# First gate of a macaron block: order of statistics and logits, and the first load of x in pieces

## The chip, the cores and the metric

The kernel runs on one core of a Trainium2 chip. The metric is device time in microseconds of one execution; runs are compared on the same chip. The engines are TensorE (PE; PEld are its weight loads), VectorE (DVE), ScalarE (ACT), GpSimd (POOL) and SyncE (SP), each with an instruction stream of its own that runs in order. DMAs are issued from SP, ACT and POOL.

## The reference

A macaron block over x of 8 x 256 tokens by 512 features, float32: a mixture of experts with half weight, attention, and the same mixture again, each on a layer norm of its input and added to it.

```python
def _L0_ffn_ref(x, gate_w, expert_w):
    gate_logits = jnp.einsum('bsh,he->bse', x, gate_w)
    top_vals, top_idx = jax.lax.top_k(gate_logits, TOP_K)
    probs = jax.nn.softmax(top_vals, axis=-1)
    ...
    expert_out = jnp.einsum('bsh,eho->bseo', x, expert_w)
    out = jnp.einsum('bseo,bse->bso', expert_out, w_e)
...
x = x + 0.5 * _L0_ffn_ref(_layernorm(x), gate_w, expert_w)
x = x + _L0_attn_ref(_layernorm(x), ...)
x = x + 0.5 * _L0_ffn_ref(_layernorm(x), gate_w, expert_w)
```

There are 8 experts of 512 x 512, and each token goes to the best 2. The kernel computes the experts' products for the chosen tokens only.

## The kernel before

Tokens stand in 16 tiles of 128 rows, x resident in SBUF (`xres`). The tiles make four quarters of four (`QUARTERS`, `QT`, `GR` = 4). Stages follow one another: the first gate, the first expert stage (`ffn(0)`), attention over eight batches of two tiles (`B` = 2) with the second gate spread between its steps, and the second expert stage. Every engine's stream is written out by hand, and semaphores tie them; nothing is reordered by a scheduler. The lines below are those of the profile of the kernel before.

The change touches the first gate, where five streams work at once:

- SP loads x by quarters (L225, one semaphore `s_x[q]` each), then three attention weights and a bias. Later it stores each normalised tile to DRAM (`xn_rows`, L235), from where the expert stage gathers its rows.
- TensorE turns a tile of x (`turned`, L1085: four 128 x 128 transposes), two tiles ahead of the gate products. `products(t)` (L1107) multiplies a tile, copied back by ScalarE, with the gate weights, whose column means (L1124) have been subtracted by VectorE (L616). The products of four tiles stand by expert in one bank; ScalarE copies it out (L484), and `logits(i)` (L1115) turns it so that tokens stand in rows. `prefix(q)` (L1158 to L1162) counts the chosen tokens of a quarter, `inverse(q)` (L1171) finds the row of each place.
- ScalarE copies each turned tile out of its bank (L475), and behind that normalises the tile that is four back (`normalised`, L462) into one of four buffers, which is free when the store of four tiles ago has landed. Two half casts of expert 0's weights (`high_part`, L454) stand behind the normalisations at tiles 12 and 14.
- VectorE takes the statistics of a quarter (`scaled(q)`: four bn_stats, L603, and four bn_aggr, L606), chooses (`choose(q)`, L710 to L727: best experts and a mask) and places (`place(q)`, L741 to L791: a place for each token). `end()` writes the rows to gather (L829).
- POOL makes scale and shift of a quarter from its statistics and behind each loads two experts' weights (L356, 1 MB each). When the rows are known and all stores have landed, it gathers the first rows (L375), and the expert stage begins.

Each `prefix(q)` waits on TensorE for VectorE's mask, and `place(q)` waits on VectorE for the prefix. `inverse(q-1)` and `prefix(q)` stand in TensorE's stream behind the products of the fourth tile of the next quarter (tile 11 for quarter 1, tile 15 for quarter 2). The stream ends with `prefix(3)`, filling matmuls (`fill`, L1091) and `inverse(3)`.

Of the kernel before, what the change touches and what calls it, by code (L numbers as in the profile page):

```python
# [40 lines left out]
QUARTERS, QT = 4, T // 4  # L41
# [7 lines left out]
B = SEQ // P  # L49
# [13 lines left out]
def build(nc, x, wqk, bqk, wv, bv, wo, bo, gate_w, expert_w, out):  # L63
# [5 lines left out]
    with ExitStack() as ctx:  # L69
# [3 lines left out]
        def sem(name):  # L73
            return ctx.enter_context(nc.semaphore(name))
# [8 lines left out]
        xres = sb("xres", [P, T, D], F32)  # L83
# [15 lines left out]
        bstat = sb("bstat", [P, QT, 6], F32)  # L99
        mv = sb("mv", [P, T, 2], F32)  # L100
# [75 lines left out]
        s_x = [sem(f"s_x{q}") for q in range(QUARTERS)]  # L176
# [3 lines left out]
        def sems(stage_name, *names):  # L180
# [3 lines left out]
        G = sems("gate", "bn", "stat", "eps", "rstd", "shift", "neg", "xn")  # L184
        turn = {n: sem("turn_" + n) for n in ("tr", "xt", "mm", "by_e", "logit")}
# [7 lines left out]
        s_pair = [sem(f"s_pair{b}") for b in range(QT)]  # L193
        s_out = [sem(f"s_out{b}") for b in range(QT)]
        s_ones, s_lanes = sem("s_ones"), sem("s_lanes")
        A = {n: sem("a_" + n) for n in (
            "clean", "bn", "stat", "eps", "rstd", "shift", "nmean", "xn", "tr", "xt", "qkv", "bias", "v", "qk_hi", "qk_lo",
            "kq_tr", "kq_sb", "s", "max", "m_hi", "m_lo", "q2_tr", "q2_sb", "st", "exp", "pv", "ot_sb", "o_nat", "rec", "o",
# [22 lines left out]
        @block.sync  # L221
        def _(sp):
            x_q = x_rows.rearrange("(t p) d -> p t d", p=P)
            for q in range(QUARTERS):
                sp.dma_start(xres[:, q * QT:(q + 1) * QT, :], x_q[:, q * QT:(q + 1) * QT, :]).then_inc(s_x[q], 16)  # L225
            sp.dma_start(wqk_nat, wqk).then_inc(s_nat, 16)
            sp.dma_start(wv_nat, wv).then_inc(s_nat, 16)
            sp.dma_start(wo_nat[:, :, 0:HD], wo.rearrange("(c p) j -> p c j", p=P)).then_inc(s_nat, 16)
            sp.dma_start(wo_nat[:, :, HD:HD + 1], bo.rearrange("(c p a) -> p c a", p=P, a=1),
                         allow_slow_non_contiguous=True).then_inc(s_nat, 16)  # L230

            def gate(k):
                for t in range(T):
                    sp.wait_ge(G[k]["xn"], t + 1)
                    sp.dma_start(xn_rows[t * P:(t + 1) * P, :], stored[k][t % GR]).then_inc(G_store[k][t % GR], 16)  # L235

            def scattered(k, tiles):

                for s in range(U):
                    sp.wait_ge(F_st[k][s], 16 * len(range(s, tiles, U)))  # L240

            def load_again(n):

                e = LENT + n
                sp.dma_start(w_raw[:, e * DC * D:(e + 1) * DC * D].rearrange("p (c n) -> p c n", c=DC),
                             expert_w[e].rearrange("(c p) n -> p c n", p=P)).then_inc(s_again[n], 16)

            def load_back(k, t):
                m, _ = home(k, t)
                for j in range(TOPK):  # L250
                    sp.dma_start(back[m][j], y_rows[j * TOK + t * P:j * TOK + (t + 1) * P, :]).then_inc(s_back[m][j], 16)

            def store(t):
                sp.wait_ge(C[1]["both"], t + 1)
                sp.dma_start(out_rows[t * P:(t + 1) * P, :], xres[:, t, :]).then_inc(s_out[t % QT], 16)

            def ffn(k):
                for t in range(BACKED):
                    if t % QT == 0:
                        scattered(k, E * (t // QT) + AHEAD)  # L260
                    if t >= 2:
                        sp.wait_ge(C[k]["both"], t - 1)
                    load_back(k, t)
                    if k == 1 and t >= 2:
                        store(t - 2)
                if k == 1:
                    for t in range(BACKED - 2, BACKED):
                        store(t)

            gate(0)  # L270
            ffn(0)
            scattered(0, NT)
            for t in range(BACKED, T):
                sp.wait_ge(C[0]["both"], t)
                load_back(0, t)
            gate(1)
            sp.wait_ge(R[1]["used"], QUARTERS)
            load_again(0)
            for b in range(GR):
                sp.wait_ge(G_store[1][b], 16 * (T // GR))  # L280
            load_again(1)
            sp.wait_ge(R[1]["wexp"], 1)
            load_again(2)
            ffn(1)
            scattered(1, NT)

            y_pairs = y_rows.rearrange("(j n) d -> n j d", j=TOPK)
            for b in range(QT):
                t = BACKED + b
                sp.dma_start(fbuf[:, 2 * b:2 * b + 2, :], y_pairs[t * P:(t + 1) * P]).then_inc(s_pair[b], 16)  # L290
            for t in range(BACKED, T):
                store(t)
            for b in range(QT):
                sp.wait_ge(s_out[b], 16 * QT)
# [3 lines left out]
        def _(pool):  # L298
# [104 lines left out]
            def scales(i):  # L403

                if i:
                    pool.wait_ge(A["xn"], B * i)
                if i >= 2:
# [187 lines left out]
        def _(dve):  # L595
# [12 lines left out]
            def gate():  # L608
                choose, place, end = first_route[0:3]

                def scaled(q):
                    dve.wait_ge(s_x[q], 16)
                    stats(G[0], q * QT, QT, mv[:, q * QT:(q + 1) * QT])

                dve.wait_ge(s_gsum, 1)
                nc.vector.tensor_tensor(gate_sb, gate_sb, bank[5][:, 0:E].unsqueeze(1).broadcast_to([P, DC, E]),  # L616
                                        ALU.subtract).then_inc(s_gc, 1)
                scaled(0)
                scaled(1)
                choose(0)  # L620
                scaled(2)
                place(0)
                scaled(3)
                for q in range(1, QUARTERS):
                    choose(q)
                    place(q)
                end()
# [440 lines left out]
        def _(pe):  # L1068
# [23 lines left out]

            def gate():
                def turned(t):
                    pe.wait_ge(s_x[t // QT], 16)
                    if t >= GR:
                        pe.wait_ge(turn["xt"], t - GR + 1)
                    turn_row(bank[t % GR], xres[:, t, :]).then_inc(turn["tr"], 1)

                def products(t):  # L1100
                    i, b = t // GR, t % GR
                    pe.wait_ge(turn["xt"], t + 1)
                    if b == 0 and i:
                        pe.wait_ge(turn["by_e"], i)
                    for c in range(DC):
                        cols = slice(c * P, (c + 1) * P)
                        mm = nc.tensor.matmul(bank[4][0:E, b * P:(b + 1) * P], gate_sb[:, c, :], normed_t[b][:, cols],  # L1107
                                              start=(c == 0), stop=(c == DC - 1))
                    mm.then_inc(turn["mm"], 1)

                def logits(i):

                    pe.wait_ge(turn["by_e"], i + 1)
                    for b in range(GR):
                        mm = nc.tensor.matmul(bank[7][:, bass.ds((GR * i + b) * E, E)], by_expert[:, b * P:(b + 1) * P], ident[0:E, 0:E],  # L1115
                                              start=True, stop=True)
                    mm.then_inc(turn["logit"], 1)

                prefix, inverse = first_route
                turned(0)  # L1120
                turned(1)
                pe.wait_ge(s_gw, 16)
                for c in range(DC):
                    mm = nc.tensor.matmul(bank[5][:, 0:E], average, gate_sb[:, c, :], start=(c == 0), stop=(c == DC - 1))  # L1124
                mm.then_inc(s_gsum, 1)
                pe.wait_ge(s_const, 15)
                pe.wait_ge(s_gc, 1)
                for t in range(T):
                    i, b = t // GR, t % GR
                    if t + 2 < T:  # L1130
                        turned(t + 2)
                    products(t)
                    if b == 1 and i:
                        logits(i - 1)
                    if b == 3 and i >= 2:
                        inverse(i - 2)
                    if b == 3 and i:
                        prefix(i - 1)
                logits(T // GR - 1)
                turn_weights()  # L1140
                inverse(QUARTERS - 2)
                pe.wait_ge(s_w_hi, 1)
                fill(4, bank[3])
                prefix(QUARTERS - 1)
                fill(14, bank[3])
                inverse(QUARTERS - 1)
                fill(10, bank[3])
# [240 lines left out]
```

## Time and profile before

| | us |
|---|---|
| median of 3 runs | 531.48 |
| lowest and highest | 530.98, 534.83 |
| the profiled execution | 532.44 |
| its span, first to last instruction | 530.7 |
| TensorE busy in the span | 489.6 (92%) |
| VectorE busy | 286.1 (54%) |
| ScalarE busy | 216.9 (41%) |
| GpSimd busy | 216.6 (41%) |

The profile is of one execution. Busy shares are over all stages. In the chain of waits each step names what released the next; in a timeline row, what stands in brackets is the idle time of the engine before the row and what ended it. The timeline gives a matmul in float32 as two passes, so eight of them stand for four instructions.

### The profile page before, as it was taken

The page shows a single profiled execution, that of the slowest core. Times are in us where ns is not written, and L with a number is a line of the kernel's source. Part 1 is how long each engine was busy: PE and PEld are TensorE (multiplying, and loading weights), DVE is VectorE, ACT ScalarE, POOL GpSimd, SP SyncE. Part 2 cuts the span into 40 slices and gives each one's busy share as a digit, 9 for nine tenths or more (in the row PEclk, how much of TensorE's full clock was granted, in tenths as well). Part 3 has the DMA queues.
Part 4 walks back from the last instruction along what each step waited for, and adds up shares of the span by engine and source line. Part 5 has one row for each costly group of instructions (what it writes and reads, how often), then busy time and mean ns, then how long its engine had stood idle before and what let it go on. Part 6 is the DMA issues. An engine that isn't in the chain of part 4 may idle for free.

```text
span 530.7 us, 8748 instructions
## 1 busy us (share of the span) xinstructions
PE 489.6 (92%) x2626; PEld 359.1 (68%) x2627; DVE 286.1 (54%) x827; ACT 216.9 (41%) x384; POOL 216.6 (41%) x265
## 2 busy tenths in 40 slices
PE   4988899999999998999999999999499999999980
PEld 3656688888888886655655655455388888888860
DVE  2487796223535466565686676658527222626254
ACT  2476474333333343463474564443123333333320
POOL 6440467666767641211101100000347666767530
PEclk9997799999999999999999999999779999999996
DMA  8998145547776620110101001002655457878756
GB/s 247 362 367 342 53 131 181 170 162 237 237 244 208 197 68 37 41 40 1 61 20 41 20 21 41 20 22 80 231 185 162 164 168 238 279 275 271 238 186 237
DMA packets 36318, 83.36 MB, mean 157 GB/s; under 512 B 7003, under 2 KB 7003, under 8 KB 36288
## 3 DMA queue, kind: packets, MB, share of 16 engines
q0 software_dynamic: 14720, 45.73, 26.5%
q1 hardware_dynamic: 21040, 37.23, 20.3%
q8 instruction: 16, 0.26, 0.2%
q14 instruction: 14, 0.11, 0.1%
q10 hardware_dynamic: 528, 0.02, 0.1%
HBM read 53.59 MB, written 33.03 MB: 163 GB/s over the span
## 4 chain that ended last, share of the span: by engine, by line
PE 86%; DVE 7%; DMA 4%; issue 1%; ACT 1%; POOLq 0%; DVEq 0%; ACTq 0%; SPq 0%
PE bank L1199 14%; PE bank L1201 14%; PE bank L1200 14%; PE bank L1251 11%; PE bank L1085 10%; PE bank L1230 6%; PE bank L1325 5%; PE bank L1091 3%; PE bank L1265 2%; PE bank L1107 2%; PE bank L1224 2%; DMA fbuf<-xn_rows,row_int 2%; DVE xres L890 1%; DMA xres<-in_L_attn_x 1%; PE bank L1171 1%
## 5 line engine op out<-in xcount | busy, mean ns | idle before, releaser
L1199 PE MATMUL bank<-w_hi,rbuf 128*128 x312 | 130.8, 419 | 0.0
L864 DVE TENSOR_TENSOR rbuf<-bank,rbuf 128x512 fp32r<-128x512 f32 x78 | 53.9, 691 | 142.1 <-ACT rbuf L497 142.1
L1201 PE MATMUL bank<-w_hi,rbuf 128*128 x312 | 123.8, 397 | 0.0
L1200 PE MATMUL bank<-w_lo,rbuf 128*128 x312 | 123.4, 396 | 0.0
L375 POOL DMA_INDIRECT fbuf<-xn_rows,row_int x78 | 80.1, 1027 | 95.8 <-ACT fbuf L503 38.0
L503 ACT COPY fbuf<-bank 128x512 f32<-128x512 f32 x78 | 45.8, 587 | 159.9 <-PE bank L1201 159.9
L381 POOL DMA_INDIRECT y_rows<-fbuf,row_int x78 | 89.4, 1146 | 37.8 <-issue 20.7
L907 DVE TENSOR_REDUCE rmax<-bank 128x2 f32<-128x512 f32 x64 | 42.7, 688 | 49.0 <-PE bank L1230 48.9
L1201 PEld LDWEIGHTS bank<-w_hi,rbuf 128*128 128x128 f32 x312 | 59.2, 190 | 14.6
L1251 PE MATMUL bank<-fbuf,vaug 128*32 128x256 f32 x256 | 66.9, 385 | 0.7 <-ACT fbuf L551 0.6
L1200 PEld LDWEIGHTS bank<-w_lo,rbuf 128*128 128x128 f32 x312 | 59.2, 190 | 10.4
L1199 PEld LDWEIGHTS bank<-w_hi,rbuf 128*128 128x128 f32 x312 | 59.1, 189 | 10.5
L1085 PE MATMUL bank<-ident,fbuf 128*128 128x128 f32 x376 | 58.4, 280 | 8.2 <-DMA fbuf<-xn_rows,row_int 8.0
L1085 PEld LDWEIGHTS bank<-ident,fbuf 128*128 128x128 f32 x376 | 47.0, 143 | 23.6 <-issue 11.9
L551 ACT ACTIVATE fbuf<-bank 128x512 f32<-128x512 f32 x64 | 37.5, 599 | 51.0 <-PE bank L1230 50.5
L497 ACT CAST rbuf<-bank 128x512 fp32r<-128x512 f32 x78 | 46.1, 591 | 22.1 <-PE bank L1085 22.1
L890 DVE SCALAR_TENSOR_TENSOR xres<-fbuf,w_tok,xres 128x512 f32<-128x512 f32 x52 | 38.5, 748 | 10.3 <-DMA fbuf<-y_rows 8.4
L1251 PEld LDWEIGHTS bank<-fbuf,vaug 128*32 128x32 f32 x256 | 22.9, 109 | 22.6 <-issue 1.2
L1230 PEld LDWEIGHTS bank<-rbuf 32*128 32x128 f32 x256 | 22.3, 183 | 22.6 <-issue 13.6
L1230 PE MATMUL bank<-rbuf 32*128 32x256 f32 x256 | 35.2, 320 | 1.0 <-ACT rbuf L574 1.0
L422 POOL COPY vaug<-fbuf 128x128 f32<-128x128 f32 x8 | 2.3, 293 | 72.5 <-PE bank L1230 71.9
L1091 PE MATMUL bank<-w_hi 128*128 128x512 f32 x86 | 28.1, 473 | 0.0
(214 smaller groups left out, 540.6 us busy)
## 6 DMA issues: line engine op xcount, KB each, us to landing
fbuf<-y_rows SPq DMA_DIRECT2D x44, 256.0 KB, 4.0
w_raw<-in_L_ffn_expert_w POOLq DMA_DIRECT2D x8, 1024.0 KB, 10.3
xres<-in_L_attn_x SPq DMA_DIRECT2D x4, 1024.0 KB, 11.8
xn_rows<-fbuf SPq DMA_DIRECT2D x16, 256.0 KB, 6.9
xn_rows<-w_raw SPq DMA_DIRECT2D x16, 256.0 KB, 2.0
out<-xres SPq DMA_DIRECT2D x16, 256.0 KB, 3.7
o_t<-y_rows SPq DMA_DIRECT2D x12, 256.0 KB, 5.3
w_raw<-in_L_ffn_expert_w SPq DMA_DIRECT2D x3, 1024.0 KB, 5.7
```

The costliest lines, as they stand in the source:

```text
L375: nc.gpsimd.indirect_dma_start(out=row[g % U], out_offset=None, in_=xn_rows, in_offset=bass.IndirectOffsetOnAxis(ap=row_int[:, g:g + 1], a ...
L381: nc.gpsimd.indirect_dma_start(out=y_rows, out_offset=bass.IndirectOffsetOnAxis(ap=row_int[:, NT + g:NT + g + 1], axis=0), in_=y_out[g % U ...
L497: nc.scalar.copy(xt_hi[s], bank[s][:]).then_inc(F[k]["hi"], 1)
L503: nc.scalar.copy(y_out[s], bank[U + s][:]).then_inc(F[k]["y"], 1)
L864: nc.vector.tensor_tensor(xt_lo[s], bank[s][:], xt_hi[s].bitcast(F32), ALU.subtract).then_inc(F[k]["lo"], 1)
L1085: mm = nc.tensor.transpose(o[:, c * P:(c + 1) * P], src[:, c * P:(c + 1) * P], ident[:])
L1091: nc.tensor.matmul(o[:], w_hi[:, 0:P], w_hi[:, 0:D], start=True, stop=True)
L1199: nc.tensor.matmul(bank[U + s][:], xt_hi[s][:, cols], w_hi[:, w_cols(off, c)], start=(c == 0), stop=False)
L1200: nc.tensor.matmul(bank[U + s][:], xt_hi[s][:, cols], w_lo[:, w_cols(off, c)], start=False, stop=False)
L1201: mm = nc.tensor.matmul(bank[U + s][:], xt_lo[s][:, cols], w_hi[:, w_cols(off, c)], start=False, stop=(c == DC - 1))
L1230: mm = nc.tensor.matmul(o[:, b * SEQ:(b + 1) * SEQ], stationary[r:r + KR, s, b * P:(b + 1) * P], moving[r:r + KR, s, :], start=True, stop= ...
L1251: mm = nc.tensor.matmul(bank[2][r:r + KR, at:at + SEQ], vaug[odd][:, kb, h, :], probs[h % 2][:, kb * SEQ:(kb + 1) * SEQ], start=(kb == 0), ...
```

## The change

Three edits, all in the first gate:

- SP loads the first quarter of x as two pieces of two tiles each, the first with a semaphore of its own (`s_first`). TensorE waits for it alone to turn tiles 0 and 1. VectorE takes these tiles' bn_stats ahead of the subtraction from the gate weights.
- VectorE takes the statistics of quarter 2 ahead of the choices of quarter 0, and those of quarter 3 ahead of the placing of quarter 0.
- TensorE does `logits(i - 1)` ahead of the first products of group i instead of behind its second products; the wait that these products had for the copy of the bank is now that of the logits.

```diff
@@ sync
-            for q in range(QUARTERS):
+            for t, landed in ((0, s_first), (B, s_x[0])):
+                sp.dma_start(xres[:, t:t + B, :], x_q[:, t:t + B, :]).then_inc(landed, 16)
+            for q in range(1, QUARTERS):
@@ vector
+                dve.wait_ge(s_first, 16)
+                for b in range(B):
+                    nc.vector.bn_stats(bstat[:, b, :], tile(b)).then_inc(G[0]["bn"], 1)
                 dve.wait_ge(s_gsum, 1)
                 nc.vector.tensor_tensor(gate_sb, gate_sb, bank[5][:, 0:E].unsqueeze(1).broadcast_to([P, DC, E]),
                                         ALU.subtract).then_inc(s_gc, 1)
-                scaled(0)
+                dve.wait_ge(s_x[0], 16)
+                for b in range(B, QT):
+                    nc.vector.bn_stats(bstat[:, b, :], tile(b)).then_inc(G[0]["bn"], 1)
+                for b in range(QT):
+                    dve.wait_ge(G[0]["bn"], b + 1)
+                    nc.vector.bn_aggr(mv[:, b, :], bstat[:, b, :]).then_inc(G[0]["stat"], 1)
                 scaled(1)
+                scaled(2)
                 choose(0)
-                scaled(2)
+                scaled(3)
                 place(0)
-                scaled(3)
@@ tensor
-                    pe.wait_ge(s_x[t // QT], 16)
+                    pe.wait_ge(s_first if t < B else s_x[t // QT], 16)
...
-                    if b == 0 and i:
-                        pe.wait_ge(turn["by_e"], i)
...
+                    if b == 0 and i:
+                        logits(i - 1)
                     products(t)
-                    if b == 1 and i:
-                        logits(i - 1)
```

The order of TensorE before, from the turning of tile 6 (L1085, bank2) to that of tile 8, with the products of tiles 4 and 5 (L1107) and the logits of quarter 0 (L1115):

```order
L1085 MATMUL bank2<-ident,xres 128x128 x4
L1107 MATMUL bank4<-fbuf,wqkv 8x128 x4
L1085 MATMUL bank3<-ident,xres 128x128 x4
L1107 MATMUL bank4<-fbuf,wqkv 8x128 x4
L1115 MATMUL bank7<-ident,fbuf 128x8 x4
L1085 MATMUL bank0<-ident,xres 128x128 x4
```

And now, where the same code stands at L1096, L1116 and L1124:

```order
L1096 MATMUL bank2<-ident,xres 128x128 x4
L1124 MATMUL bank7<-ident,fbuf 128x8 x4
L1116 MATMUL bank4<-fbuf,wqkv 8x128 x4
L1096 MATMUL bank3<-ident,xres 128x128 x4
L1116 MATMUL bank4<-fbuf,wqkv 8x128 x4
```

The logits have moved ahead of the two products and of the turning of tile 7. The same holds for the two later groups.

VectorE before, from its first instruction to the first choices (the MEMSETs of L710):

```order
L616 TENSOR_TENSOR wqkv<-wqkv,bank 128x4x8
L603 BN_STATS bstat<-xres 128x6 x4
L606 BN_AGGR mv<-bstat 128x2 x4
L603 BN_STATS bstat<-xres 128x6 x4
L606 BN_AGGR mv<-bstat 128x2 x4
L710 MEMSET o_t 128x8 x5
```

And now (statistics of a whole quarter at L606 and L609, the first choices at L721):

```order
L620 BN_STATS bstat<-xres 128x6 x2
L622 TENSOR_TENSOR wqkv<-wqkv,bank 128x4x8
L626 BN_STATS bstat<-xres 128x6 x2
L629 BN_AGGR mv<-bstat 128x2 x4
L606 BN_STATS bstat<-xres 128x6 x4
L609 BN_AGGR mv<-bstat 128x2 x4
L606 BN_STATS bstat<-xres 128x6 x4
L609 BN_AGGR mv<-bstat 128x2 x4
L721 MEMSET o_t 128x8 x5
```

Two of quarter 0's bn_stats stand ahead of the subtraction, and the statistics of quarter 2 stand ahead of the first choices.

VectorE before, from the end of the first placing (L790, L791) to the second choices (L713):

```order
L790 TENSOR_TENSOR o_t<-o_t 128x8
L791 SCALAR_TENSOR_TENSOR o_t<-o_t 128x8
L603 BN_STATS bstat<-xres 128x6 x4
L606 BN_AGGR mv<-bstat 128x2 x4
L713 MAX o_t<-bank 128x8 x4
```

And now (L801, L802; the choices at L724):

```order
L800 TENSOR_SCALAR o_t<-o_t 128x8
L801 TENSOR_TENSOR o_t<-o_t 128x8
L802 SCALAR_TENSOR_TENSOR o_t<-o_t 128x8
L724 MAX o_t<-bank 128x8 x4
L730 MAX_INDEX o_t<-o_t,bank 128x8 x4
```

The statistics of quarter 3 no longer stand between the first placing and the second choices; they are in front of the placing. ScalarE's and POOL's orders are unchanged, and SP's has one load more.

## Rows read from the trace of the kernel before

**Rows 1.** Chain of waits, 0 to 75 us: start us, us, what

```profile
0.80 5.60 DMA xres<-in_L_attn_x
...
33.12 2.47 DVE bstat L603 x4
...
43.28 1.84 PE bank L1107 x16
45.12 0.74 PE bank L1171 x8
...
59.65 3.44 DMA fbuf<-xn_rows,row_int
```

**Rows 2.** Stretches: us, busy us of each engine, then PEclk, DMA share, GB/s

```profile
2.00:4.00 2.00, 0.00 (x0) 0.00 (x0) 0.00 (x0) 0.60 (x1) 1.58 (x7) 1.00 0.95 228
4.00:6.00 2.00, 0.00 (x0) 0.00 (x0) 0.00 (x0) 0.00 (x0) 1.49 (x9) 1.00 1.27 358
34.00:41.00 7.00, 5.31 (x45) 3.66 (x45) 6.04 (x37) 5.02 (x8) 3.24 (x6) 0.86 1.01 376
64.00:66.00 2.00, 2.00 (x7) 1.51 (x6) 0.99 (x4) 0.59 (x1) 1.70 (x2) 0.50 0.20 29
66.00:130.00 64.00, 64.00 (x317) 52.40 (x316) 30.84 (x43) 28.95 (x48) 41.85 (x40) 1.00 0.53 176
```

**Rows 3.** Timeline, the two hand-overs and the last choices: start us, us, engine line op

```profile
37.39 0.19 PE L1158 MATMUL bank<-o_t,before 128*128 128x32 f16 x1 [1.69 <-DVE o_t L727]
...
46.08 0.19 DVE L741 TENSOR_TENSOR o_t<-bank,o_t 128x32 f32<-128x32 f32 x1 [1.13 <-PE bank L1162]
...
51.09 0.25 DVE L713 MAX8 o_t<-bank 128x8 f32<-128x8 f32 x2
```

**Rows 4.** Timeline of ScalarE: normalisation of tiles 2, 6, 10; cast; copy of 15

```profile
22.14 0.81 ACT L462 ACTIVATE fbuf<-xres,shifts,rstd 128x512 f32<-128x512 f32 x1
...
32.45 0.81 ACT L462 ACTIVATE fbuf<-xres,shifts,rstd 128x512 f32<-128x512 f32 x1 [0.72 <-DMA xn_rows<-fbuf]
...
41.38 0.81 ACT L462 ACTIVATE fbuf<-xres,shifts,rstd 128x512 f32<-128x512 f32 x1 [1.10 <-DMA xn_rows<-fbuf]
42.09 1.03 ACT L454 CAST w_hi<-w_raw 128x1024 fp32r<-128x1024 f32 x1
43.03 0.58 ACT L475 COPY fbuf<-bank 128x512 f32<-128x512 f32 x1
```

**Rows 5.** Timeline of TensorE at its start: column means, turning of tile 2

```profile
8.26 1.71 PE L1124 MATMUL bank<-wqkv,fbuf 128*128 128x8 f32 x8
...
10.30 1.09 PE L1085 MATMUL bank<-ident,xres 128*128 128x128 f32 x4 [0.33 <-issue]
```

**Rows 6.** DMA issues, gate weights: size, us from issue to landing

```profile
wqkv<-in_L_ffn_gate_w ACTq DMA_DIRECT2D x1, 16.0 KB, 5.8
```

**Rows 7.** Stores of line L235: those of tiles 2, 6 and 15, one by one

```profile
L235 SPq DMA_DIRECT2D xn_rows<-fbuf x1: 319/319/319, 23.0 to 23.0; - x1
...
DMA to landing us min/median/max: 9.4/9.4/9.4
...
L235 SPq DMA_DIRECT2D xn_rows<-fbuf x1: 320/320/320, 33.3 to 33.3; - x1
...
DMA to landing us min/median/max: 8.0/8.0/8.0
...
L235 SPq DMA_DIRECT2D xn_rows<-fbuf x1: 320/320/320, 51.4 to 51.4; - x1
...
DMA to landing us min/median/max: 2.0/2.0/2.0
```

**Rows 8.** Timeline of ScalarE, first copy of the expert stage

```profile
64.34 0.59 ACT L497 CAST rbuf<-bank 128x512 fp32r<-128x512 f32 x1 [5.96 <-PE bank L1085]
```

**Rows 9.** DMA from 20 to 35 us: queues (packets, MB, share), issues (landing us)

```profile
q0 software_dynamic: 1103, 4.26, 79.1%
q1 hardware_dynamic: 720, 1.31, 23.0%
...
w_raw<-in_L_ffn_expert_w POOLq DMA_DIRECT2D x3, 1024.0 KB, 11.1
xn_rows<-fbuf SPq DMA_DIRECT2D x8, 256.0 KB, 7.9
```

More of the change, by code:

```diff
@@ L195, in build @@
         s_ones, s_lanes = sem("s_ones"), sem("s_lanes")
+        s_first = sem("s_first")
         A = {n: sem("a_" + n) for n in (
```

## The prediction

> **What bounds the kernel now.** I read the chain of waits first, to see whether the edited stage is on the path at all. It is: the chain runs through the first gate without a break until the first gather of rows at 59.65 us, the start of the expert stage [rows 1]. Behind that TensorE decides: from 66 to 130 us it is busy for the whole 64.00 us at full clock [rows 2]. So a microsecond that the gate gives back should be given back by the whole kernel, unless something else starts the expert stage.
>
> Inside the gate the chain changes owner: the load of x (0.80 + 5.60 = 6.40 us), then TensorE, then VectorE, with the four bn_stats of quarter 3 (2.47 us from 33.12) on it, then TensorE's last two logit products (43.28, 1.84 us) and the inverse of quarter 1 behind them [rows 1]. The reader should see there that VectorE isn't the bound of the whole gate. The timeline shows the two hand-overs. TensorE stood idle 1.69 us before the prefix of quarter 1, until VectorE had written its mask; later VectorE stood idle 1.13 us before its row at 46.08 (placing quarter 2), until TensorE had done the prefix of quarter 2 [rows 3]. Removing VectorE's work ahead of the first hand-over brings only what the second one lets through.
>
> The third look was at what else feeds that second hand-over. The prefix of quarter 2 stands on TensorE behind the products of tile 15, which need ScalarE's copy of tile 15 at 43.03 (0.58 us, done at 43.61). On ScalarE that copy stands behind the normalisation of tile 10 (41.38) and half of expert 0's weight cast (1.03 us), and tile 10 had waited 1.10 us for a store of normalised rows to land [rows 4]. There are four buffers for these rows, so tile 10 waits for tile 6's store, tile 6 for tile 2's.
>
> **The change part by part.** *First quarter of x in two pieces.* The two windows before 6 us move 228 and 358 GB/s [rows 2]: 456 and 716 KB. 1049 KB are through at 4 + 593/358 = 5.66 us, and the load lands at 6.40, 0.74 us later. Half of it, 524 KB, is through at 4 + 68/358 = 4.19 us, so by the same 0.74 us I estimate that the first piece lands at 4.93: 1.47 us sooner. TensorE then turns tiles 0 and 1 and multiplies the gate's column means. These started at 8.26 [rows 5], and they also need the gate weights, which land 5.8 us after their issue, itself at 0.8 as x's: at 6.6 [rows 6]. The gain is therefore at most 8.26 - 6.6 = 1.66 us and at least nothing; 1.47 lies inside, and I take it. The second piece is needed for tile 2, at 10.30 before [rows 5], some 8.8 now, more than 2 us behind the old landing of the whole quarter. The extra DMA issue costs SyncE's queue a little, hidden because the other quarters queue behind the first in any case. The Trainium skill, "DMA: Bandwidth & Descriptors", section on the anatomy of one DMA, has about 2.0 us plus bytes over 436 GB/s for one transfer. By that estimate the piece would land at 0.8 + 2.0 + 1.2 = 4.0 us and the gate weights would decide, a gain of 1.66 instead of 1.47; for the whole quarter the rule gives 0.8 + 4.4 = 5.2 us against the 6.40 of the trace, so the measurement stays ahead.
>
> VectorE's first two bn_stats now stand ahead of the subtraction from the gate weights that TensorE waits for. They take about 1.2 us (half of the 2.47 in [rows 1]) from 4.93 and are over before the column means are. No cost; without that cover it would be 1.2 us.
>
> *Statistics of quarters 2 and 3.* They leave the path between the first choices and the second: in the old order the four bn_stats of each, 2.47 us [rows 1], and their short aggregation. Quarter 2 goes into VectorE's idle time ahead of the first logits, quarter 3 into its wait for the first prefix. So the mask of quarter 1 comes at least 2.5 us sooner and TensorE's wait of 1.69 us goes. What is late next: the copy of tile 15 on ScalarE. POOL's scales of quarters 2 and 3 come sooner too, and with them the loads of experts 4 to 7, which stand behind them on POOL and no longer wait for a placing; DMA was full there already (376 GB/s from 34 to 41 us [rows 2]).
>
> *Logits one group sooner.* The four small products go ahead of the next group's products instead of behind its second tile. The dropped wait costs and gains nothing: the logits wait for the same copy in the same place. The products of tiles 4, 8 and 12 come about 1 us later; ScalarE needs them only for copies three tiles on.
>
> *The sum.* The chain of stores is shifted, not shortened. Tile 2 was normalised from 22.14 to 22.95; its store was issued at 23.0 and took 9.4 us, which released tile 6 at 32.45; that store was issued at 33.3 and took 8.0 us, which released tile 10 at 41.38 [rows 4, 7]. With both latencies kept, all of it moves by 1.47 us, and tile 15's copy ends at 43.61 - 1.47 = 42.14. A tile's products take 0.92 us (half of 1.84) and before they ended at 43.28 + 1.84 = 45.12 because TensorE was late itself; now they end at 43.06. That is 2.06 us sooner: 1.47 from x and 0.59 of TensorE's lateness. VectorE keeps up, as its choices of quarter 2 end at least 2.5 us sooner than before. Inverse, prefix, placing and the last quarter follow unchanged, so the first gather starts about 2.0 us sooner, at 57.6. Nothing else holds it: the last store, issued at 51.4, lands 2.0 us later, at 53.4 [rows 7], and ScalarE, its weight casts done, stood idle 5.96 us before the first copy of the expert stage at 64.34 [rows 8].
>
> One open price is TensorE's clock. It was granted 0.50 of full speed (1.2 of 2.4 GHz) from 64 to 66 us, after an idle stretch, and was back at 1.00 when the experts' products began [rows 2]. If it comes back later against the earlier start, a product's twelve matmuls run at the lower level: with a stage that is busy throughout, 2 us at 0.50 cost 1 us, twice that at worst. Nothing below zero is to be had, since these products already ran at 1.00. I take zero, as the idle stretch and the filling matmuls move along, and keep 0 to 2 us for the range.
>
> The execution profiled took 532.44 us with a span of 530.7; the 1.7 us around it stay. The sum makes the span 528.7 and, on the median of 531.48, 529.5 us, a gain of 0.4%. A measurement of this kernel can tell about 1% (5.3 us) from no change.
>
> **The rivals.** *VectorE alone decides* (stores get quicker). For it: two statistics of 2.5 us and a wait of 1.69 us do leave its chain. Against it: tile 10's wait of 1.10 us for a store [rows 4] is not VectorE's. The choices of the last quarter can't start before their logits, whose products before ended at 45.12; with a copy of 0.58 us and the logits themselves (about 1 us, as a tile's products) that is 47 us, against the 51.09 at which these choices started [rows 3]. If all of that came through, the gain would be about 4 us: 527.5.
>
> *The stores get slower*, the case on the other side. Experts 4 to 7 are queued sooner, so stores have weight traffic beside them throughout. In the window from 20 to 35 us the weight loads took 11.1 us and the stores 7.9 [rows 9]. If each of the two stores on the chain takes the loads' 11.1 us, it costs 22.2 - 17.4 = 4.8 us, less the 2.0: 2.8 us slower, 534.3. It decides from the point where the two latencies together exceed 17.4 + 2.0 = 19.4 us. Against it: both latencies were measured beside weight loads, and in that window the stores' queue moved 720 packets to the weights' 1103 [rows 9]. The Trainium skill, "DMA: Bandwidth & Descriptors", section on queues, rings and completion order, says that each DMA engine takes turns between the queues packet by packet. By that rule a longer queue of weights takes no larger share, and this rival's 4.8 us would be near 0; the packets of the window don't contradict it.
>
> *The split brings nothing*: the first piece lands no sooner than 6.4, for instance because both pieces' packets mix. Then only 0.59 us is left: 530.9.
>
> **How the numbers follow.** Forecast 0.54, VectorE alone 0.18, the split brings nothing 0.15, slower stores 0.10, something else 0.03. The forecast's own range is 528.7 to 531.5 (gate weights as the bound; the clock's 2 us). To hold 8 in 10 I reach down to 526.8, past VectorE alone, and up to 532.8, past the split; the slower stores are left out. Faster by over 1% would need 526.2 or less, beyond VectorE alone: 0.05. Slower by over 1%, 536.8, would need over 12 us for each store on the chain: 0.02. Within 1%: 0.93.
>
> **What would show it.** Right: tiles 0 and 1 turned from about 5 us; no wait of TensorE for the mask of quarter 1; VectorE idle some 2 us or more before placing quarter 2; tile 10 still waiting for a store, at about 39.9; the first gather near 57.6; the expert stage and all behind it as long as before. Wrong: VectorE without a wait before placing quarter 2 and a gather near 55.5 (VectorE alone), or tile 10 after 42 us (slower stores), or tile 0 turned only after 6 us. The prediction fails as a whole if the time after the gather changes by more than the gate's.

## The result, and the profile after

The changed kernel took 537.13 us (median of 4 runs, 535.75 to 537.83), the kernel before 531.56 (4 runs, 530.98 to 534.83). The ratio over the runs is 1.0089 (of the medians alone, 1.0105), with a 95% interval from 1.0058 to 1.0119: slower by 0.9%. The forecast was 529.5, its range ended at 532.8; both miss, and the sign is wrong. The profiled execution took 536.72 us with a span of 535.0, 4.3 us more than before.

TensorE has the same work to do: it is busy 0.2 us longer than before in a span that is 4.3 us longer.

```profile
PE 489.8 (92%) x2626; PEld 359.1 (67%) x2627; DVE 286.2 (54%) x827; ACT 216.3 (40%) x384; POOL 215.5 (40%) x265
```

The chain of waits of the changed kernel, start and length in us, against [rows 1]:

```profile
4.55 1.94 PE bank L1096 x8
6.49 1.51 PE bank L1133 x8
...
17.35 0.82 ACT fbuf L465
18.18 15.53 DMA xn_rows<-fbuf
33.79 0.82 ACT fbuf L465
34.63 6.92 DMA xn_rows<-fbuf
...
63.53 3.52 DMA fbuf<-xn_rows,row_int
```

The first gather starts at 63.53, 3.9 us later than before (59.65). What lies behind it is as long as it was: 535.0 - 63.53 = 471.5 us against 530.7 - 59.65 = 471.1. So 3.9 of the 4.3 us are lost ahead of the gather, and the row to look at is the longest one: a store of normalised rows that is 15.53 us under way. It is that of tile 0, and tile 4 needs its buffer; the 6.92 us behind it are tile 4's own store. The chain of before held no such store.

Rows of the changed kernel's timeline, in order of time (start us, us, engine line op; in brackets the idle time before it and what ended it). They answer to [rows 3 to 5]:

```profile
6.29 1.71 PE L1133 MATMUL bank<-wqkv,fbuf 128*128 128x8 f32 x8
...
8.33 1.09 PE L1096 MATMUL bank<-ident,xres 128*128 128x128 f32 x4 [0.33 <-issue]
...
12.55 1.61 POOL L359 DMA_DIRECT2D w_raw<-in_L_ffn_expert_w  x2
...
30.42 0.19 DVE L738 TENSOR_TENSOR o_t<-o_t 128x32 f16<-128x32 f32 x1
...
33.79 0.81 ACT L465 ACTIVATE fbuf<-xres,shifts,rstd 128x512 f32<-128x512 f32 x1 [8.99 <-DMA xn_rows<-fbuf]
...
35.13 1.87 PE L1116 MATMUL bank<-fbuf,wqkv 128*8 128x128 f32 x8 [8.09 <-ACT fbuf L478]
...
47.28 0.57 ACT L478 COPY fbuf<-bank 128x512 f32<-128x512 f32 x1
...
49.91 0.19 DVE L752 TENSOR_TENSOR o_t<-bank,o_t 128x32 f32<-128x32 f32 x1 [1.06 <-PE bank L1171]
```

At first everything is ahead of before. The column means start at 6.29 (8.26), tile 2 is turned at 8.33 (10.30), and VectorE, which has work until then, ends the mask of quarter 1 at 30.6, where TensorE had waited for it until 37.39 [rows 3, 5]. But ScalarE has stood idle since 24.8: for 8.99 us, until the store of tile 0 has landed, and TensorE for 8.09 us behind it. In the kernel before, the same normalisation, of tile 4, had waited 0.78 us for that store:

```profile
28.49 0.81 ACT L462 ACTIVATE fbuf<-xres,shifts,rstd 128x512 f32<-128x512 f32 x1 [0.78 <-DMA xn_rows<-fbuf]
```

The copy of tile 15 comes at 47.28 instead of 43.03 [rows 4], quarter 2 is placed at 49.91 instead of 46.08 [rows 3]: the 3.8 us that the gather shows.

One row in the middle is easily passed over. POOL's first load of an expert's weights is issued at 12.55; before, it was at 14.87:

```profile
14.87 1.62 POOL L356 DMA_DIRECT2D w_raw<-in_L_ffn_expert_w  x2
```

Who is hurt by it is seen in the DMA issues (size, us from issue to landing). Of the changed kernel:

```profile
rwork<-in_L_attn_Wo_w SPq DMA_DIRECT2D x1, 128.0 KB, 19.1
...
wqkv<-in_L_ffn_gate_w ACTq DMA_DIRECT2D x1, 16.0 KB, 3.8
rwork<-in_L_attn_Wo_b SPq DMA_DIRECT2D x1, 2.0 KB, 22.3
```

The same issues of the kernel before:

```profile
rwork<-in_L_attn_Wo_w SPq DMA_DIRECT2D x1, 128.0 KB, 11.3
...
rwork<-in_L_attn_Wo_b SPq DMA_DIRECT2D x1, 2.0 KB, 10.4
```

These two loads, of Wo and of its bias, are the last ones that SyncE queues before the 16 stores. The change touches neither. Wo was issued at 7.5 and landed at 18.8, the bias at 9.4 and landed at 19.8; now they are issued at 7.1 and 9.4 and land at 26.2 and 31.7. The store of tile 0, issued at 18.2 behind them, lands at 33.7:

```profile
L238 SPq DMA_DIRECT2D xn_rows<-fbuf x1: 343/343/343, 18.2 to 18.2; - x1
...
DMA to landing us min/median/max: 15.5/15.5/15.5
```

The two loads are cut into small pieces: 128 KB of Wo as 512 pieces of 256 bytes, 2 KB of bias as 512 pieces of 4 bytes. What that means beside weight traffic is told by the queues from 20 to 30 us of the changed kernel (packets, MB, share; q0 carries POOL's loads, q1 SyncE's loads and stores):

```profile
DMA packets 1821, 3.78 MB, mean 378 GB/s; under 512 B 880, under 2 KB 880, under 8 KB 1819
...
q0 software_dynamic: 915, 3.50, 92.3%
q1 hardware_dynamic: 904, 0.26, 11.3%
```

Both queues get through equally many packets, 915 and 904. But a packet of the weights has 3.8 KB on average, and one of these loads 256 or 4 bytes, so SyncE's queue moves 0.26 MB. At 880 small packets in 10 us a load of 512 takes 5.8 us, with pieces of 256 bytes as with pieces of 4; counted from the landing ahead of each, Wo and bias take 6.5 and 5.5 us. The Trainium skill, "DMA: Bandwidth & Descriptors", section on queues, rings and completion order, says that a DMA engine takes turns between its queues packet by packet. The 915 and 904 packets of this window fit turns of equal length; whether the packet of that section is the one that the profile counts, no run here shows.

The one microsecond from 17 to 18 us shows how near the kernel before was to this. In it SyncE's queue passed 705 packets, nearly all of them small, while the weights were only arriving:

```profile
DMA packets 720, 0.19 MB, mean 194 GB/s; under 512 B 683, under 2 KB 683, under 8 KB 720
...
q1 hardware_dynamic: 705, 0.13, 106.8%
q0 software_dynamic: 15, 0.06, 36.3%
```

The changed kernel in the same microsecond, with the load of the weights issued 2.3 us sooner:

```profile
q0 software_dynamic: 47, 0.19, 78.8%
q1 hardware_dynamic: 71, 0.05, 26.7%
```

The margin was smaller than the 2.3 us of the issue. Read in quarters of a microsecond, the first packets of the weights pass between 16.75 and 17.0 us in the changed kernel and between 17.5 and 17.75 before: 0.75 us sooner was enough.

### The profile page after: what moved, and what is told of

Read it like the earlier page. It is cut to its first block, busy times and chain, and to the rows that moved or that the text cites. A ratio compares the mean times of both kernels' runs of the same rounds, so it can differ in the third digit from the quotient of the medians.

```text
span 535.0 us, 8747 instructions
## 1 busy us (share of the span) xinstructions
PE 489.8 (92%) x2626; PEld 359.1 (67%) x2627; DVE 286.2 (54%) x827; ACT 216.3 (40%) x384; POOL 215.5 (40%) x265
## 4 chain that ended last, share of the span: by engine, by line
PE 82%; DMA 7%; DVE 5%; ACT 2%; issue 2%; POOL 1%; POOLq 0%; ACTq 0%; DVEq 0%; SPq 0%
PE bank L1208 14%; PE bank L1210 14%; PE bank L1209 13%; PE bank L1260 11%; PE bank L1096 9%; PE bank L1239 5%; PE bank L1334 5%; DMA xn_rows<-fbuf 4%; PE bank L1102 3%; PE bank L1274 2%; PE bank L1233 2%; DMA fbuf<-xn_rows,row_int 2%; DVE xres L901 1%; PE bank L1116 1%; PE bank L1180 1%
## 5 line engine op out<-in xcount | busy, mean ns | idle before, releaser
L1096 PE MATMUL bank<-ident,fbuf 128*128 128x128 f32 x376 | 58.4, 280 | 7.9 <-DMA fbuf<-xn_rows,row_int 7.7
L1096 PEld LDWEIGHTS bank<-ident,fbuf 128*128 128x128 f32 x376 | 47.0, 143 | 23.4 <-issue 11.7
L1260 PEld LDWEIGHTS bank<-fbuf,vaug 128*32 128x32 f32 x256 | 22.9, 109 | 22.6 <-issue 1.2
L1239 PEld LDWEIGHTS bank<-rbuf 32*128 32x128 f32 x256 | 22.3, 183 | 22.6 <-issue 13.6
```

The lines of the kernel that those rows point to most:

```text
L1096: mm = nc.tensor.transpose(o[:, c * P:(c + 1) * P], src[:, c * P:(c + 1) * P], ident[:])
L1239: mm = nc.tensor.matmul(o[:, b * SEQ:(b + 1) * SEQ], stationary[r:r + KR, s, b * P:(b + 1) * P], moving[r:r + KR, s, :], start=True, stop= ...
L1260: mm = nc.tensor.matmul(bank[2][r:r + KR, at:at + SEQ], vaug[odd][:, kb, h, :], probs[h % 2][:, kb * SEQ:(kb + 1) * SEQ], start=(kb == 0), ...
```

## The experiments

Two theories stood against each other. A: the split lets the experts' weights flow before SyncE's queue has passed Wo and its bias, and the stores wait behind these. B: the prediction's rival, the new order queues experts 4 to 7 sooner, and the deeper queue of weights slows the stores. Each ratio below is against runs of the kernel before on the same chip beside it; their median was 531.47 us for the first four experiments, 532.79 for the next four and 532.40 for the last two.

**The split alone.** The kernel before with the first edit only: SyncE's two pieces, the two waits and VectorE's first statistics.

```diff
-            for q in range(QUARTERS):
+            for t, landed in ((0, s_first), (B, s_x[0])):
+                sp.dma_start(xres[:, t:t + B, :], x_q[:, t:t + B, :]).then_inc(landed, 16)
+            for q in range(1, QUARTERS):
...
```

> The kernel before with the first edit alone: first quarter of x in two pieces, old order of statistics and logits. Theory A (small loads in the way): the stores of normalised rows stand in SyncE's queue behind the loads of Wo and of its bias, which are cut into very small pieces; where expert weights already flow, each of those pieces waits its turn beside a large weight packet, and the stores wait behind them. The split starts expert 0's load about 2.3 us sooner (12.6 instead of 14.9), so it should do this alone: Wo's bias lands at about 30 us or later instead of 19.8, the first store takes 14 to 17 us instead of 7.8, and the kernel takes 535 to 540 us. Theory B (depth of the weight queue: experts 4 to 7 issued sooner take DMA from the stores): experts 4 to 7 are issued as late as before here, so the first store takes 7 to 10 us and the kernel 529 to 531.5 us.

It took 536.78 us, ratio 1.0102 (1.0078 to 1.0126): the whole loss. POOL's first load was issued at 12.57, Wo landed at 24.1 and the bias at 30.8. The first store took 13.0 us, just under the 14 to 17 of A and 2.5 us less than in the changed kernel: it was issued 0.3 us later, the bias landed 0.9 us sooner, and the store landed 0.7 us behind the bias instead of 2.0. ScalarE waited for that store once, 5.9 us. The two loads among the DMA issues of this kernel:

```profile
rwork<-in_L_attn_Wo_w SPq DMA_DIRECT2D x1, 128.0 KB, 17.0
...
rwork<-in_L_attn_Wo_b SPq DMA_DIRECT2D x1, 2.0 KB, 21.5
```

And the gather in its chain of waits:

```profile
63.76 3.56 DMA fbuf<-xn_rows,row_int
```

**The order alone.** The other two edits, without the split.

```diff
                 scaled(1)
-                choose(0)
                 scaled(2)
-                place(0)
+                choose(0)
                 scaled(3)
+                place(0)
...
-                    products(t)
-                    if b == 1 and i:
+                    if b == 0 and i:
                         logits(i - 1)
+                    products(t)
```

> The kernel before with the second and third edit alone: statistics of quarters 2 and 3 ahead, logits sooner, x in four whole quarters. Theory A (small loads in the way): expert 0's load is issued at about 14.9 as before, Wo and its bias are through by about 20 us, the first store takes 7 to 10 us, and the kernel takes 527 to 531.5 us. Theory B (depth of the weight queue): experts 4 to 7 are queued sooner as in the changed kernel, the first four stores take over 12 us each and the kernel 534 to 538 us.

531.21 us, 0.9991 (0.9978 to 1.0004). The loads of experts 4 to 7 are issued from 21.9 us on, those of 6 and 7 from 26.2. That is 8 and 12 us sooner than before (29.9 and 37.9) and within 2 us of the changed kernel (19.9 and 24.5), and the bias still takes 10.0 us and the first store 7.8. B's cause is here and the loss is not. The bias's load among the DMA issues:

```profile
rwork<-in_L_attn_Wo_b SPq DMA_DIRECT2D x1, 2.0 KB, 10.0
```

The stores and the gather in the chain:

```profile
22.23 9.44 DMA xn_rows<-fbuf
...
32.59 7.03 DMA xn_rows<-fbuf
...
58.04 3.37 DMA fbuf<-xn_rows,row_int
```

Without the split the chain is the one that the prediction drew: the store of tile 2 releases tile 6, whose store releases tile 10, and tile 15's copy follows. The two latencies are 16.5 us together, and the gather starts 1.6 us sooner than before. The total doesn't show it: in the profiled run the stretch behind the gather was 530.5 - 58.04 = 472.5 us, 1.4 longer than before's.

**Wo and its bias from another engine's queue.** The changed kernel, with these two loads issued by ScalarE behind the gate weights.

```diff
-            sp.dma_start(wo_nat[:, :, 0:HD], wo.rearrange("(c p) j -> p c j", p=P)).then_inc(s_nat, 16)
...
             act.dma_start(gate_sb, gate_w.rearrange("(c p) e -> p c e", p=P)).then_inc(s_gw, 16)
+            act.dma_start(wo_nat[:, :, 0:HD], wo.rearrange("(c p) j -> p c j", p=P)).then_inc(s_nat, 16)
...
```

> The changed kernel with the loads of Wo and its bias issued from ScalarE, behind the gate weights, instead of from SyncE: same bytes, another queue. Theory A (small loads in the way): nothing small stands before the stores any more, the first store takes 7 to 10 us, tile 4 is normalised before 28 us, and the kernel takes 526 to 530 us. Theory B (depth of the weight queue): the weights are queued as in the changed kernel, the first store still takes 14 us or more and the kernel 535 to 538 us.

531.07 us, 0.9994 (0.9973 to 1.0014): the loss is gone, but the gain that I expected on top of it isn't there. The first store took 9.2 us, and ScalarE still waited for stores, 11 times, as the list of waits shows (us in total, times, longest):

```profile
ACT fbuf L462 <- DMA xn_rows<-fbuf: 9.1, 11, 2.7
```

The gather in the chain:

```profile
58.54 3.40 DMA fbuf<-xn_rows,row_int
```

The small pieces now took their turns beside x. From 5 to 12 us their queue (q10) passed 935 packets, and SyncE's moved 1.33 MB of x, against 1.69 MB in the changed kernel. The queues of this window (packets, MB, share):

```profile
q1 hardware_dynamic: 678, 1.33, 61.3%
...
q10 hardware_dynamic: 935, 0.13, 11.5%
```

So quarter 1 of x landed at 13.5 instead of 11.6 us, and what was left in SyncE's queue met the weights, whose load had gone out at 12.57: quarter 3 landed at 22.9 (17.2), Wv at 26.0 (19.7), the first store 1.8 us behind it. Moving the two loads made the blockade shorter; it didn't remove its cause.

**Experts 4 to 7 held back.** The changed kernel; POOL waits for expert 1's landing before it loads 4 and 5, and for expert 3's before 6 and 7.

```diff
                 gate_scales(0, q, QT)
+                if q >= 2:
+                    pool.wait_ge(s_w[2 * q - 3], 16)
                 load_expert(2 * q)
```

> The changed kernel with the loads of experts 4 and 5 held until expert 1 has landed, and those of 6 and 7 until expert 3 has. Theory A (small loads in the way): experts 0 to 3 still flow beside the small loads, Wo's bias lands after 28 us, the first store takes 13 us or more, and the kernel takes 535 to 540 us. Theory B (depth of the weight queue): with at most two or three weight loads in the queue the first store takes 7 to 10 us and the kernel 529 to 532 us.

536.21 us, 1.0091 (1.0070 to 1.0112): nothing won. The weights' queue is shorter (experts 4 and 5 issued from 26.24), and the bias takes the same 22.3 us. B is refuted from this side too. The bias's load among the DMA issues:

```profile
rwork<-in_L_attn_Wo_b SPq DMA_DIRECT2D x1, 2.0 KB, 22.3
```

The gather in the chain:

```profile
64.61 3.53 DMA fbuf<-xn_rows,row_int
```

**The first expert load behind the bias.** The changed kernel; POOL waits until Wo and its bias have landed.

```diff
                 gate_scales(0, q, QT)
+                if q == 0:
+                    pool.wait_ge(s_nat, 16 * 4)
                 load_expert(2 * q)
```

> The changed kernel with POOL's first expert load held until Wo and its bias have landed; queues as in the changed kernel. Theory A (small loads in the way): without weights beside them the small loads are through by about 19 us, the first store takes 7 to 10 us, VectorE's earlier order counts, and the first gather starts at 57 to 59.5 us; 528 to 532 us in all. If something else in the changed order slows the stores (theory C: the earlier stores themselves or the earlier scales), the first store still takes over 12 us and the kernel 535 us or more.

527.97 us, 0.9915 (0.9886 to 0.9945), better than I had expected. The load goes out at 19.71, 7.2 us later than in the changed kernel, the bias takes 9.9 us, and the first four stores 2.2, 3.4, 7.7 and 8.6. The timeline of POOL:

```profile
19.71 1.61 POOL L359 DMA_DIRECT2D w_raw<-in_L_ffn_expert_w  x2 [7.09 <-DMA rwork<-in_L_attn_Wo_b]
...
55.13 1.07 POOL L380 DMA_INDIRECT fbuf<-xn_rows,row_int  x1 [23.04 <-DMA xn_rows<-fbuf]
```

The gather starts at 55.13, and what releases it has changed: it is the last store, which landed at 54.28, no longer VectorE's row numbers. The third and fourth store still take 7.7 and 8.6 us beside the weights, with no small load ahead of them; that much is not the small loads' doing.

**The early load alone.** The kernel before, with none of the edits; only the loads of experts 0 and 1 go ahead of the first scales.

```diff
             constants_8(0)
+            load_expert(0)
+            load_expert(1)
             for q in range(QUARTERS):
                 gate_scales(0, q, QT)
-                load_expert(2 * q)
-                load_expert(2 * q + 1)
+                if q:
+                    load_expert(2 * q)
+                    load_expert(2 * q + 1)
```

> The kernel before, none of the change in it, with the loads of experts 0 and 1 issued ahead of the first scales on POOL, at about 10.6 us instead of 14.9. Theory A (small loads in the way): the weights flow beside the small loads, Wo's bias lands at 28 us or later instead of 19.8, the first store takes 11 us or more, and the kernel takes 534 to 540 us although nothing of the gate's order is changed. Theory C (something of the changed order): the first store takes 7 to 10 us and the kernel 530 to 533 us.

537.08 us, 1.0089 (1.0057 to 1.0122): the same loss without anything of the change. The first store took 10.9 us, a little under the 11 expected, and ScalarE waited 3.94 us for it. POOL's timeline has the load:

```profile
10.50 1.60 POOL L356 DMA_DIRECT2D w_raw<-in_L_ffn_expert_w  x2
```

The DMA issues show who pays:

```profile
rwork<-in_L_attn_Wo_w SPq DMA_DIRECT2D x1, 128.0 KB, 22.1
...
rwork<-in_L_attn_Wo_b SPq DMA_DIRECT2D x1, 2.0 KB, 22.0
```

And the gather in the chain:

```profile
64.86 3.49 DMA fbuf<-xn_rows,row_int
```

**Sixteen buffers for the normalised rows.** The changed kernel; every tile has a buffer of its own, in the part of the weights' area that the casts reach last, and ScalarE waits for no store in the first gate.

```diff
-        stored = (normed, [spare(4 + n) for n in range(GR)])
+        stored = ([w_hi_f[:, (E // 2) * DC * D + t * D:(E // 2) * DC * D + (t + 1) * D] for t in range(T)],
+                  [spare(4 + n) for n in range(GR)])
...
-                if t >= GR:
+                if k == 1 and t >= GR:
                     act.wait_ge(G_store[k][t % GR], 16 * (t // GR))
```

> The changed kernel with sixteen buffers for the normalised rows instead of four (in the part of the high weights that is written only in the expert stage), so that ScalarE waits for no store; the small loads stay where they are. Theory A says that the blocked stores cost only by ScalarE's waits for their landing: the first stores still take 14 us or more, but no normalisation waits, the last store lands at 50 to 54 us, the first gather starts at 54.5 to 57 us, and the kernel takes 526 to 529 us. If the stores' landing itself holds the gather, the gather starts past 58 us and the kernel takes 530 us or more.

527.09 us, 0.9889 (0.9863 to 0.9916). The blockade is all there (bias 21.7 us, first store 14.3 us), but nobody waits for it: the last store, issued at 43.0, landed 8.5 us later at about 51.5, and no normalisation waited. In this kernel's chain no store stands ahead of the gather, but TensorE and VectorE, from the products of tile 15 on:

```profile
38.46 1.04 PE bank L1119 x8
...
54.51 3.46 DMA fbuf<-xn_rows,row_int
```

So in this kernel the blocked stores cost time only through ScalarE's waits for buffers. This version beats both kernels.

**Sixteen buffers in the kernel before.** The same edit without the change.

> The kernel before with sixteen buffers for the normalised rows instead of four, none of the change in it. If the four buffers were what paced the gate before too (as the prediction's chain of stores says), the second hand-over comes sooner, but VectorE's old order then decides: the first gather at 57.5 to 59 us, 529.5 to 531.5 us in all, 1.5 to 4 us behind the changed kernel with sixteen buffers. If the change's order is worth nothing of itself, the two kernels with sixteen buffers are within 0.1% of each other.

531.16 us, 0.9975 (0.9960 to 0.9990). The gather starts at 58.94, as expected: there the waits for stores were worth 0.7 us, and behind them VectorE's order decided, as the last experiment shows. The row of the chain:

```profile
58.94 3.54 DMA fbuf<-xn_rows,row_int
```

**Both remedies.** The changed kernel with sixteen buffers and with POOL's wait for the bias.

> The changed kernel with both remedies: sixteen buffers for the normalised rows, and the first expert load held until Wo and its bias have landed. If the blocked stores cost only by ScalarE's waits, the second remedy adds nothing to the first: the first gather starts at 54 to 55.5 us as with sixteen buffers alone, held by VectorE's chain or by the last store, and the kernel takes 526 to 528 us. If the stores' late landing still costs with sixteen buffers, this kernel is another 1 us or more faster (gather before 53.5 us). If instead the later weight loads leave too little DMA time, the last store lands after 54 us and the gather starts after 55.5 us.

529.24 us, 0.9940 (0.9918 to 0.9963), the gather at 55.77: less than the buffers alone. Weights that start later still flow when the last stores need the DMA engines: from 43 to 55 us their queue moves 2.58 MB here, and 0.51 MB from 43 to 52 us with the buffers alone. The last store landed at 54.92, and POOL waited for it, as the list of waits shows:

```profile
POOL fbuf L383 <- DMA xn_rows<-w_hi_f: 23.4, 1, 23.4
```

**The order and sixteen buffers, without the split.**

> The kernel before with the second and third edit (order of statistics and logits) and sixteen buffers, x in four whole quarters: against the changed kernel with sixteen buffers it lacks only the split, against the kernel before with sixteen buffers it has only the order more. If the split is worth the time by which the first transposes start sooner, the first gather comes 1.5 to 2.2 us later than with the split, at 56 to 56.8 us, and the order is worth the rest of the 4.4 us between the two kernels with sixteen buffers, 2.2 to 2.9 us. If the split is worth nothing once VectorE's chain decides, the gather starts at 54.5 to 55 us.

528.38 us, 0.9928 (0.9904 to 0.9952), the gather at 55.00. With the stores out of the way, the new order brings 58.94 - 55.00 = 3.9 us of gate. Buffers alone brought 0.7 us and the order alone 1.6, both together bring 59.65 - 55.00 = 4.7: two chains, of stores and of VectorE's order, lay close to each other, and shortening one leaves the other. The split on top of it brings 55.00 - 54.51 = 0.5, not the 1.5 to 2.2 that I had expected. The two totals were taken on different chips, and their ratios to before (0.9928, 0.9889) have intervals that overlap.

Not tried: the loads of Wo and of the bias in larger pieces, or issued behind the stores. By the mechanism either should take the blockade away; for the bias alone it would be about half, as Wo's pieces held the queue for 6.5 us and the bias's for 5.5.

## Why the prediction was wrong

*What bounds the kernel.* Right in the place: the gate up to the first gather decides, and the chain of stores holds back what VectorE gives, since the order alone brought 1.6 us of the 3.9 that it brings with buffers enough. But VectorE's order was nearly as long a chain: relieving the stores alone brought 0.7. The stage behind the gather kept its length (471.5 us against 471.1), and TensorE's clock, behind its wait for the gather, was granted 0.50 of full speed for about 2 us as before (67.5 to 69.5, against 64 to 66), so of the clock's 0 to 2 us at most 0.4 came.

*The split.* The gain was under-sized. The first piece landed at 4.4 us, not 4.93, and tile 2 was turned 1.97 us sooner, not 1.47. The upper bound of 1.66 was none: it rested on the gate weights' 5.8 us [rows 6], but they took 3.8 once a smaller load stood beside them. A latency that was measured in traffic isn't a bound when the change takes that traffic away. The estimate from the Trainium skill, "DMA: Bandwidth & Descriptors", section on the anatomy of one DMA, had the piece land at 4.0 us; the section gives its figures for DMAs that GpSimd issues, and x goes out from SyncE. A gain here turned out to be the harm, as it also moved POOL.

*Statistics and logits.* Right: the mask of quarter 1 came almost 7 us sooner (30.6 against 37.4), TensorE's wait for it is gone, and the order alone costs nothing in the total. With buffers enough it is worth 3.9 us of gate, near the 4 of "VectorE alone".

*The sum.* This is the step that failed: "With both latencies kept, all of it moves by 1.47 us". The store of tile 2 took 9.4 us before [rows 7] and 17.1 now; the first four took 15.5 to 17.8, and tile 4, which had waited 0.78 us, waited 8.99. The latency of a store was not a property of the store: it held what was still queued ahead of it. The part on POOL counted experts 4 to 7 as moving up and forgot experts 0 and 1, whose load stands behind the scales of quarter 0 and so moves with the split, by 2.3 us. And SyncE's part named the quarters of x, not the two loads of small pieces behind them. Before, their pieces passed mostly in the microsecond from 17 to 18, in which the first weights arrived; with the weights' first packets 0.75 us sooner, most of them had to pass beside the weights.

*The rival "the stores get slower"* had the right sign, a time of 534.3 and a chance of 0.10, but the wrong cause. The depth of the weights' queue did not make the loss (it is missing in the order alone, and whole with the experts held). Its sign, tile 10 after 42 us, was seen (45.63). The condition that it named, two latencies over 19.4 us, was met: the stores of tiles 2 and 6 took 17.1 and 6.9 us, together 24.0. That is 6.6 more than before's 17.4, and tile 2 was normalised 2.4 sooner (19.71 against 22.14), which leaves 4.2, the delay of tile 15's copy. The argument used against it, that queues take turns packet by packet, fits the equal counts of 915 and 904 and cuts the other way: with turns by packet, a queue of small packets moves next to nothing (0.26 MB against 3.50).

*The total.* The chance of slower by over 1% was 0.02, within 1% was 0.93; measured is 0.9%. The text took 1% as about what can be told from no change; this effect of 0.9% was told by 4 runs on either side.

## What to carry to other kernels

A latency from a trace may be carried over to a changed kernel only with what stood ahead of it in its queue and beside it on the engines: before writing "with the latency kept", list the queue and look at when each entry passed. A load of many tiny pieces is paid by the piece as soon as another queue is full, so it should stand behind the transfers that someone waits for (not tried here), or be through before the heavy traffic starts, as with the weights held back. And whoever starts a load sooner should look at which queues share the engines from that moment on; in this kernel buffers enough made the question harmless.

## What the runs showed of the hardware

A load of 2 KB in 512 pieces held its queue about as long as one of 128 KB in 512 pieces. From the landing ahead of each, the bias and Wo took 6.7 and 5.8 us in the split alone and 5.5 and 6.5 in the changed kernel, where the weights were flowing, and 1.0 and 0.4 us in the kernel before. The same count of pieces in ScalarE's queue slowed x and Wv in SyncE's instead.

A gain in the gate can be hidden by the end of the kernel. The order alone started the gather 1.6 us sooner, and its total can't be told from before's. In its profiled run the gain is all there up to TensorE's last matmul, 455.4 us behind the gather in both kernels; the 1.4 us are lost behind it, where the results are put together: 17.0 us there against 15.7 before and 15.7 to 16.4 in the other profiles. The load of the experts' results in its chain of waits took 7.09 us there, the one in before's 3.70. Whether that comes with the order or by chance stays open. For the loads on ScalarE, whose gather came 1.1 us sooner, the interval of the total (0.9973 to 1.0014) still holds a gain of that size.
